# Last node stage of a two-layer graph network in batches of four tiles, with direct gather indices

### What is the reference?

```python
h = jnp.maximum(_layernorm(x, axis=-1), 0.0)
msg = jax.nn.relu(jnp.concatenate([h[src], edge_attr], axis=-1) @ W_msg + b_msg)
summed = jax.ops.segment_sum(msg, dst, num_segments=n)
counts = jax.ops.segment_sum(jnp.ones((msg.shape[0],), x.dtype), dst, num_segments=n)
mean_msg = summed / jnp.maximum(counts, 1.0)[:, None]
u = jnp.concatenate([h, mean_msg], axis=-1) @ W_upd + b_upd
mu = jnp.mean(u, axis=-1, keepdims=True)
var = jnp.mean(jnp.square(u - mu), axis=-1, keepdims=True)
u = (u - mu) * jax.lax.rsqrt(var + LN_EPS) * gamma + beta
x = x + jax.nn.relu(u + h)
```

### What was edited?

The last stage now goes in 24 batches of four tiles and one of two, written out without a loop. The copy of the indices is gone: a gather takes its column from `mem.last` directly, its rows go to one of eight slots, and each slot has a semaphore of its own, so that a tile is turned as soon as it has landed. The turned tiles, the products and the norm's small tensors have two buffers each, by the batch's parity. The product of a batch is made after the second tile of the next batch has been turned. SyncE loads the own parts of the first two batches, and from then on stores batch b and then loads batch b+2. `own_dram` has a row for each partition instead of one for each partition and batch, and the stage that fills it writes it so.

```diff
-def gather_last_rows(pool, s, last, table, staged, rows, copied, begun, landed, used, b, k, u):
-
-    reach(pool, used[k], u)
-    pool.tensor_copy(staged[:, k, :], last[:, bass.ds(b * BATCH, BATCH)]).then_inc(copied, 1)
-    pool.wait_ge(copied, b + 1)
-    pool.sem_inc(begun, 1)
-    for t in range(BATCH):
-        pool.indirect_dma_start(rows[:, k, t, :], None, table,
-                                bass.IndirectOffsetOnAxis(staged[:, k, t:t + 1], 0)).then_inc(landed[k], 16)
+def batches_of(s, width, last_ones):
+
+    whole = s.tiles - sum(last_ones)
+    assert whole % width == 0
+    sizes = [width] * (whole // width) + list(last_ones)
+    firsts = [sum(sizes[:b]) for b in range(len(sizes))]
+    return list(zip(firsts, sizes))
...
-                sp.dma_start(mem.own_dram[b * P:(b + 1) * P, :], own[:, k].rearrange("p t d -> p (t d)")
+                sp.dma_start(mem.own_dram[:, b * (BATCH * D):(b + 1) * (BATCH * D)], own[:, k].rearrange("p t d -> p (t d)")
                              ).then_inc(own_stored[k], 16)
...
-    D = s.d
+    D, W = s.d, 4
+    batches = batches_of(s, W, (2,))
...
+        landed = [sem(f"landed{t}") for t in range(2 * W)]
+        own_landed, stored = ([sem(f"{x}{k}") for k in range(2)] for x in ("own_landed", "stored"))
+        rows = sb("rows", [P, 2 * W, D])
+        rowsT, own, update, normal, result = (
...
+        turned = [ctx.enter_context(nc.psum_tensor(f"after_turned{k}", [P, W, P], F32)) for k in range(2)]
+        product = [ctx.enter_context(nc.psum_tensor(f"after_product{k}", [P, W, D], F32)) for k in range(2)]
...
         def _(pool):
-            over_batches(pool, s, lambda b, k, u, lagged: gather_last_rows(
-                pool, s, mem.last[BY_DST], mem.result_dram, staged, rows, copied, begun, landed, turned_rows, b, k, u))
+            for tile in range(s.tiles):
+                t = tile % (2 * W)
+                reach(pool, rows_turned, tile - 2 * W + 1)
+                pool.indirect_dma_start(rows[:, t, :], None, mem.result_dram,
+                                        bass.IndirectOffsetOnAxis(mem.last[BY_DST][:, tile:tile + 1], 0)
+                                        ).then_inc(landed[t], 16)
 
...
+            def project(b, size):
+                k = b % 2
                 pe.wait_ge(rowsT_ready, b + 1)
-                for t in range(BATCH):
+                reach(pe, combined, batches[b - 1][0] if b >= 2 else 0)
+                for t in range(size):
                     mm = pe.matmul(product[k][:, t, :], rowsT[:, k, t, :], mem.wu_mean[:], start=True, stop=True)
                 mm.then_inc(product_ready, 1)
-            over_batches(pe, s, step)
+
+            for b, (first, size) in enumerate(batches):
+                reach(pe, rowsT_ready, b - 1)
+                for tile in range(first, first + size):
+                    pe.wait_ge(landed[tile % (2 * W)], (tile // (2 * W) + 1) * 16)
+                    pe.transpose(turned[b % 2][:, tile - first, :], rows[:, tile % (2 * W), :], mem.ident
+                                 ).then_inc(rows_turned, 1)
+                    if tile == first + 1 and b:
+                        project(b - 1, batches[b - 1][1])
...
+            for b, (first, size) in enumerate(batches):
+                act.wait_ge(rows_turned, first + size)
+                reach(act, product_ready, b - 1)
+                act.copy(rowsT[:, b % 2, 0:size], turned[b % 2][:, 0:size]).then_inc(rowsT_ready, 1)
+                if b:
+                    normalise(b - 1, batches[b - 1][1])
+            normalise(last, batches[last][1])
...
+            def finish(b):
+                k, (first, size) = b % 2, batches[b]
+                at = slice(first * D, (first + size) * D)
+                dve.wait_ge(normalised, first + size)
+                some = normal[:, k, 0:size]
+                dve.tensor_tensor(some, some, mem.gamma[:].unsqueeze(1).to_broadcast([P, size, D]), ALU.mult
+                                  ).then_inc(weighed, 1)
+                flat = some.rearrange("p t d -> p (t d)")
                 dve.wait_ge(weighed, b + 1)
-                dve.sem_inc(passed, 1)
-                dve.tensor_tensor(flat, flat, mem.h_beta[:, batch], ALU.add).then_inc(summed, 1)
+                dve.tensor_tensor(flat, flat, mem.h_beta[:, at], ALU.add).then_inc(summed, 1)
                 dve.wait_ge(summed, b + 1)
-                reach(dve, stored[k], u * 16)
-                dve.sem_inc(passed, 1)
-                dve.scalar_tensor_tensor(result[:, k].rearrange("p t d -> p (t d)"), flat, 0.0, mem.x[:, batch],
+                reach(dve, stored[k], b // 2 * 16)
+                dve.scalar_tensor_tensor(result[:, k, 0:size].rearrange("p t d -> p (t d)"), flat, 0.0, mem.x[:, at],
                                          ALU.max, ALU.add).then_inc(finished, 1)
 
-            def step(b, k, u, lagged):
-
-                dve.wait_ge(own_landed[k], (u + 1) * 16)
+            for b, (first, size) in enumerate(batches):
+                k = b % 2
+                dve.wait_ge(own_landed[k], (b // 2 + 1) * 16)
                 dve.wait_ge(product_ready, b + 1)
-                dve.sem_inc(passed, 1)
-                for t in range(BATCH):
+                for t in range(size):
                     dve.scalar_tensor_tensor(update[:, k, t, :], product[k][:, t, :],
-                                             mem.scale[:, bass.ds(b * BATCH + t, 1)], own[:, k, t, :],
+                                             mem.scale[:, first + t:first + t + 1], own[:, k, t, :],
                                              ALU.mult, ALU.add).then_inc(combined, 1)
-                dve.wait_ge(combined, (b + 1) * BATCH)
-                measure_rows(norm, dve, b, lambda t: update[:, k, t, :])
-                lagged(finish)
-                make_scale_and_shift(norm, dve, b)
-            over_batches(dve, s, step)
-            finish(*last_batch(s))
+                for t in range(size):
+                    dve.wait_ge(combined, first + t + 1)
+                    dve.bn_stats(statistics[:, k, t, :], update[:, k, t, :]).then_inc(measured, 1)
+                dve.wait_ge(measured, first + size)
+                for t in range(size):
+                    dve.bn_aggr(moments[:, k, t, :], statistics[:, k, t, :]).then_inc(moments_made, 1)
+                if b:
+                    finish(b - 1)
+                dve.wait_ge(rooted, b + 1)
+                dve.reciprocal(inverse[:, k, 0:size], root[:, k, 0:size]).then_inc(inverted, 1)
+                dve.wait_ge(inverted, b + 1)
+                dve.scalar_tensor_tensor(shift[:, k, 0:size], moments[:, k, 0:size, 0], -1.0, inverse[:, k, 0:size],
+                                         ALU.mult, ALU.mult).then_inc(shifted, 1)
+            finish(last)
...
+            def load(b):
+                k, (first, size) = b % 2, batches[b]
+                reach(sp, combined, batches[b - 1][0] if b >= 2 else 0)
+                sp.dma_start(own[:, k, 0:size].rearrange("p t d -> p (t d)"),
+                             mem.own_dram[:, first * D:(first + size) * D]).then_inc(own_landed[k], 16)
+
+            def store(b):
+                k, (first, size) = b % 2, batches[b]
                 sp.wait_ge(finished, b + 1)
-                sp.dma_start(node_rows(out, b), result[:, k]).then_inc(stored[k], 16)
-
-            def step(b, k, u, lagged):
-                if not isinstance(b, int) or b >= 2:
-                    sp.wait_ge(combined, (b - 1) * BATCH)
-                sp.dma_start(own[:, k].rearrange("p t d -> p (t d)"), mem.own_dram[bass.ds(b * P, P), :]
-                             ).then_inc(own_landed[k], 16)
-                if not isinstance(b, int) or b >= 2:
-                    store(b - 2, k, u - 1)
-            over_batches(sp, s, step)
-            store(batches - 2, 0, batches // 2 - 1)
-
-            first, full = (batches - 1) * BATCH * P, s.nodes // P - (batches - 1) * BATCH
-            sp.wait_ge(finished, batches)
-            sp.dma_start(out[first:first + full * P, :].rearrange("(t p) d -> p t d", p=P), result[:, 1, 0:full, :]
-                         ).then_inc(stored[1], 16)
-            sp.dma_start(out[first + full * P:s.nodes, :], result[0:s.nodes % P, 1, full, :]).then_inc(stored[1], 16)
-            sp.wait_ge(stored[0], batches // 2 * 16)
-            sp.wait_ge(stored[1], (batches // 2 + 1) * 16)
-
-
-
+                full = min(size, s.nodes // P - first)
+                sp.dma_start(out[first * P:(first + full) * P, :].rearrange("(t p) d -> p t d", p=P),
+                             result[:, k, 0:full]).then_inc(stored[k], 16)
+                if full < size:
+                    sp.dma_start(out[(first + full) * P:s.nodes, :], result[0:s.nodes % P, k, full, :]
+                                 ).then_inc(stored[k], 16)
+
+            load(0)
+            load(1)
+            for b in range(last + 1):
+                store(b)
+                if b + 2 <= last:
```

(78 more changed lines are left out.)

### What did one profiled run look like?

How to read it: one execution, slowest core, us unless ns; L and a number is a source line. 1 busy time by engine, 2 the same in 40 slices (tenths; PEclk the granted TensorE clock), 3 DMA queues, 4 the chain that set the end, 5 groups by cost and what they waited for, 6 DMA issues and landing times. The chain is left out here.

```text
span 4742.5 us, 60133 instructions
## 1 busy us (share of the span) xinstructions
PE 3453.8 (73%) x14456; PEld 2102.7 (44%) x14456; DVE 2696.2 (57%) x6052; ACT 1229.1 (26%) x3247; POOL 3312.5 (70%) x3452
## 2 busy tenths in 40 slices
PE   3467888888889999989676666666666666666644
PEld 3433343444444444444576444444444444444433
DVE  9878888888666666666465333333333333333336
ACT  6501111111112222222365222222222222222223
POOL 0057777777777777777575777777777777777765
PEclk8779999999999999999798888888888888888865
DMA  4046677667777777777686555555555555555533
GB/s 117 29 168 246 247 252 257 251 246 262 258 263 264 262 263 265 264 263 262 194 249 186 154 157 159 157 157 160 157 158 158 155 157 159 159 158 157 158 106 117
DMA packets 345524, 925.80 MB, mean 195 GB/s; under 512 B 81998, under 2 KB 123126, under 8 KB 295320
## 3 DMA queue, kind: packets, MB, share of 16 engines
q1 hardware_dynamic: 167272, 556.12, 31.8%
q0 software_dynamic: 119296, 264.20, 21.2%
q10 hardware_dynamic: 58800, 103.64, 6.5%
HBM read 383.83 MB, written 539.80 MB: 195 GB/s over the span
## 5 line engine op out<-in xcount | busy, mean ns | idle before, releaser
L839 POOL DMA_INDIRECT e_rows<-h_dram,index x1564 | 1523.1, 974 | 739.1 <-issue 476.4
L750 POOL DMA_INDIRECT e_rows<-message_dram,e_staged x1564 | 1476.6, 944 | 516.0 <-issue 445.6
L888 DVE SCALAR_TENSOR_TENSOR e_best<-e_best,mask,e_z 128x512 f32<-128x512 f32 x1564 | 1168.5, 747 | 522.4 <-PE e_z L924 422.6
L924 PE MATMUL e_z<-fc_w,e_hT 128*128 128x512 f32 x3128 | 1450.1, 605 | 1.3 <-DVE e_best L888 1.1
L1114 PE MATMUL e_z<-e_rows,ident_wide 128*128 128x512 f32 x782 | 535.0, 773 | 520.1 <-DMA e_rows<-message_dram,e_staged 519.0
L924 PEld LDWEIGHTS e_z<-fc_w,e_hT 128*128 128x128 f32 x3128 | 574.2, 195 | 568.8 <-issue 482.7
L1174 DVE SCALAR_TENSOR_TENSOR e_total<-e_total,mask,e_message 128x128 f32<-128x128 f32 x1564 | 542.7, 347 | 277.5 <-ACT e_message L1144 98.9
L945 ACT COPY e_hT<-e_turned 128x512 f32<-128x512 f32 x391 | 229.1, 586 | 1670.6 <-PE e_turned L916 1633.7
L743 DVE COPY e_staged<-index 128x4 int32 (+1 forms) x392 | 76.5, 196 | 974.7 <-PE e_z L1117 971.6
L1117 PEld LDWEIGHTS e_z<-wm_attr,e_attrT 128*128 128x128 f32 x3128 | 499.4, 227 | 252.3 <-issue 252.3
L1144 ACT ACTIVATE e_message<-e_z 128x512 f32<-128x512 f32 x391 | 227.6, 582 | 1070.5 <-PE e_z L1117 1064.3
(11 more groups left out here) (174 smaller groups left out, 2513.3 us busy)
## 6 DMA issues: line engine op xcount, KB each, us to landing
best_dram<-e_best SPq DMA_DIRECT2D x391, 1024.0 KB
result_dram<-e_total ACTq DMA_DIRECT2D x391, 256.0 KB
e_attr<-in_edge_attr_dram SPq DMA_DIRECT2D x391, 224.0 KB
e_rows<-h_dram,index POOLq DMA_INDIRECT x1564
e_rows<-message_dram,e_staged POOLq DMA_INDIRECT x1564
e_attr<-in_edge_attr_dram SPq DMA_DIRECT2D x391, 30.0 KB
h_dram<-h SPq DMA_DIRECT2D x14, 448.0 KB
message_dram<-between_message SPq DMA_DIRECT2D x14, 448.0 KB, 4.7
```

Source lines behind the costliest of these rows:

```text
L750: pool.indirect_dma_start(rows[:, ch, j, :], None, table, bass.IndirectOffsetOnAxis(staged[:, ch, j:j + 1], 0)).then_inc(landed[ch], 16)
L839: pool.indirect_dma_start(rows[:, ch, j, :], None, mem.h_dram, bass.IndirectOffsetOnAxis(mem.index[edges.n][:, c + j:c + j + 1], 0)).then_ ...
L888: dve.scalar_tensor_tensor(best[:, ch, j, :], state, mem.mask[edges.n][:, c + j:c + j + 1], z[j][:], ALU.add, ALU.max).then_inc(scanned, 1)
L924: pe.matmul(z[j][:], hT[:, k, j, :], mem.fc_w[:], start=True, stop=True).then_inc(z_ready[j], 1)
```

### How long did it take before?

| what | us |
| --- | --- |
| median of 3 runs | 4748.82 (4747.99 to 4749.82) |
| the profiled execution's own time | 4744.42 |
| span of its profile | 4742.5 |
| last stage: first gather starts | 4575.64 |
| last stage: last gather starts | 4714.01 |
| GpSimd busy, whole span | 3312.5 (70%) |
| VectorE busy, whole span | 2696.2 (57%) |

### Faster or slower?

Run time went up by 1.1%.

The changed kernel took 4803.88 us, the median of 5 runs (4798.1 to 4806.36), against 4748.82 us before (5 runs, 4747.99 to 4750.59): a ratio of 1.0109, with a 95% interval of 1.0097 to 1.0121. That is 55.1 us slower. The profiled execution took 4798.1 us, with a span of 4796.3 us.

A forecast was written before the change was run, and what follows sets the result against it. The own load's exposed landing was to make VectorE's period 8.9 us; from the third combine near 4600, 22 periods reach 4796, plus 11 gives 4807 against 4742.5. That 64.5 us more meant 4813 us, range 4783 to 4838.

The forecast's parts named there:

- The exposed stretch: Last stage, from a batch's result to the next combine: waiting for the own load in every iteration, estimated at 4.0 us together.
- The two issues: SyncE in each last-stage iteration: 0.18 us from result to store issue and 0.68 us more to the load's issue.
- the landing: Own load in each iteration: a landing like a gather's 2.7 us, plus part of 1.7 us of transfer by the engines.
- VectorE's own work: Last stage, from combine to result: seven tiles' 7.9 us scaled to four with the gaps kept, about 4.9 us.
- The period: One last-stage iteration of four tiles: 8.9 us, against 5.0 us of gathering.
- The two-tile batch with its store: Last batch of the last stage, starting at 4796: its work, store and end were to take about 11 us.
- The third combine: VectorE early in the last stage: expected near 4600, with 22 periods following until the two-tile batch.
- The way to the other side: Last stage: the load lands within the half microsecond of reciprocal and shift, gathers set the pace, 4726 us; chance of faster 0.04.
- the dropped index copies: GpSimd's gathers in the last stage: without the copies they could end some 17 us sooner, 97 x 1.25 being 121 us.
- the shorter end: Tail of the last stage, if gathers still set the pace: about 6 us less.

### Why was the prediction right, and which term of it was off?

**The cause.** The change is slower because SyncE issues the load of a batch's own part only after the store of the batch two earlier, and that store waits for VectorE's last step on that batch, which VectorE does right before it needs the load. In one profiled iteration the buffer was free at 4697.6 us, yet the load was issued at 4709.7, behind the store. The landing of the load is thus waited for in 23 iterations of the last stage, 85.8 us in all. In the kernel before, too, a load went out behind a store (4712.50 behind 4711.82), but behind that of the batch three earlier, so it had an iteration more to land, and no wait of VectorE for it shows. With the load issued ahead of the store, so that it no longer waits for that batch's result, no such wait is left and the kernel is 17.8 us faster than the one before instead of 55.1 us slower. A third buffer for the own part, with the order left as changed, gives 4721.6 us, where issuing the load first gave 4721.7. Giving the old kernel the new order, and nothing else, costs it 41.0 us. The Trainium skill's page "DMA: Bandwidth & Descriptors" has the rule in its section "Rules for kernel authors": "Issue the DMA early, do compute, wait on its semaphore late". These runs agree, with 73 us between the two orders (55.1 us slower and 17.8 us faster, each against the kernel before as it was measured beside it). That is less than the 85.8 us of waits, as VectorE waits some 16 us more for products once the loads are in time.

**The exposed stretch was sized rightly in sum, and its parts were not.** The prediction put 4.0 us between the end of a batch's result and the next combine; in the profiled iteration from the combine at 4704.90 it was 4.08 us. The two issues were taken from the old loop, 0.18 us to the store's and 0.68 us more to the load's, which leaves some 3.1 us for the landing. Measured were 0.03, 0.43 and 3.62 us. The issues came 0.40 us too long and the landing about 0.5 us too short, so that the sum fits by luck. With the new order put into the old loop, the issues still took 0.18 and 0.67 us.

**VectorE's own work was sized too long, and this is the main term that was off.** The prediction scaled the 7.9 us of seven tiles to four, kept the gaps between the steps, and came to 4.9 us; it was 4.34 us. The old iteration has 7.17 us of busy time and 0.76 us of gaps, above all 0.24 and 0.32 us ahead of the addition of `h_beta` and of the final step. In the written-out code the same steps follow each other with no idle time that the timeline shows, so all the gaps went. The busy time fell less than by the number of tiles, to 4.41 us where four sevenths would be 4.10. Which part of the rewriting took the gaps away was not tried.

**The sum.** The period was forecast at 8.9 us and was 8.35 us in the mean (22 periods from 4603.75 to 4787.49). That is 12.1 us less over the stage. The two-tile batch with its store took 8.8 us instead of 11. The third combine came at 4603.75 instead of near 4600, 3.7 us later. Together that is 10.5 us below the forecast span of 4807 us; it was 4796.3. The median, 4803.88 us, is 9 us below the 4813 forecast.

**The start of the stage was not foreseen.** The first gather began 3.4 us later than before. The edge pass ahead of it, whose code is the same, took 1950.8 us from its first to its last sum instead of 1946.0. In four other kernels with the same edge pass it took 1944.9 to 1948.5 us, and three of them differ from the changed one only in when the own part is loaded. So the 3.4 us look like the spread between executions and not like a cost of the change; what makes the spread stays open.

**The way to the other side was real, but priced too high.** If the load were hidden, the prediction saw 22.8 us to be won: 17 from the dropped index copies and 6 from the shorter end. With the load ahead of the store, 17.8 us are won. The gathers took 127.6 us from first to last in that profile, 10.8 us less than before and not 17. The forecast counted every gather at 1.25 us, but 24 of the 98 still took 1.0 to 1.45 us where most take 0.94, which makes up 6.3 us. The end after the last gather took 19.9 us instead of 28.5, 8.6 us less and not 6. These two are read from profiles of two separate comparisons, so they need not add up to the 17.8 us of the medians.

### What carries over to other kernels?

When two transfers share one in-order issuing engine, look at what the first waits for: a load placed behind a store inherits the store's wait, and with two buffers that can move its start from one iteration ahead to just before its use. Check for every prefetch when its start becomes possible and when it becomes needed, in the order of the consuming engine. If less work lies between than a landing takes, swap the order or add a buffer. Gains elsewhere in the stage, here 17.8 us, are not seen until such a wait is gone.

### What did the runs show of the hardware that was not expected?

A load of 256 KB issued late but ahead of the store took 2.93 us from issue to the combine that waited for it (2.79 to 3.02 for the loads of that size in this run, with gathers running or not). Right behind a store of the same size it took 3.62 us while gathers were running (3.42 to 3.83 over 19 loads). Later in the same kernel, once all the gathers had been issued, three such loads behind the store took 2.99, 3.06 and 2.92 us. So for loads of this size the extra 0.7 us showed with a store ahead and gathers beside it. The last load, of 128 KB, does not fit this: behind a store of 256 KB and with no gather left it took 3.43 us (issue at 4784.06, combine at 4787.49), and 2.05 us where it was issued ahead of the store. A store ahead can thus cost a load more than a microsecond without any gather; what decides it was not tried.

The issue of the load took 0.50 us on SyncE when it followed a store's issue by 0.04 us, and 0.32 us with none ahead. In the old loop, where 0.27 us lay between the two, it took 0.34 us.
